# Gate matmuls by batches in the stage before the experts, weight splits on VectorE alone, slot numbers ahead of the normalisation

**Trace summary.** One profiled execution on the slowest core, in us unless ns is written; L12 is line 12 of the kernel. 1 busy time (PEld: TensorE's weight loads), 2 busy tenths in 40 slices (PEclk: granted clock), 3 DMA queues, 4 the chain that ended last, 5 costly groups with the idle time before them and its releaser, 6 DMA issues. The chain is left out here.

```text
span 2812.4 us, 41641 instructions
## 1 busy us (share of the span) xinstructions
PE 2188.7 (78%) x15624; PEld 1422.1 (51%) x15694; DVE 1672.9 (59%) x3413; ACT 1179.7 (42%) x2185; POOL 567.4 (20%) x489
## 2 busy tenths in 40 slices
PE   6993689896408999277779999995887696788677
PEld 3552157673406888234435555653555443455544
DVE  4666965468763333456666666643777642777663
ACT  2222844335232333032225555563666443566443
POOL 2110000001273455401220000001322131322052
PEclk9996689998657999578889999996998898899999
DMA  3005000100260111233321011102000001000000
GB/s 111 1 1 156 15 1 1 46 1 1 76 230 28 46 46 42 68 88 85 93 77 36 25 36 25 25 13 90 1 1 1 11 1 60 1 1 1 37 12 23
DMA packets 75074, 113.30 MB, mean 40 GB/s; under 512 B 22916, under 2 KB 59744, under 8 KB 74208
## 3 DMA queue, kind: packets, MB, share of 16 engines
q1 hardware_dynamic: 71808, 102.24, 12.1%
q0 software_dynamic: 3072, 8.39, 0.9%
HBM read 85.38 MB, written 31.20 MB: 41 GB/s over the span
## 5 line engine op out<-in xcount | busy, mean ns | idle before, releaser
L2510 DVE TENSOR_REDUCE xa_max<-psum 128x1 f32<-128x1024 f32 (+1 forms) x256 | 248.4, 988 | 132.5 <-PE psum L2420 131.9
L2591 ACT ACTIVATE xa_work<-psum 128x1024 f32<-128x1024 f32 (+1 forms) x208 | 212.7, 1023 | 188.9 <-PE psum L2443 187.0
L2458 PE MATMUL psum<-xa_work,xa_values 128*33 128x128 f32 (+1 forms) x3328 | 223.9, 277 | 0.0
L2458 PEld LDWEIGHTS psum<-xa_work,xa_values 128*33 128x33 f32 (+1 forms) x3328 | 168.1, 111 | 73.7 <-issue 70.2
L2781 PE MATMUL psum<-wqkv_l,x_hl_l 128*128 128x512 bf16 x538 | 136.9, 400 | 65.7 <-POOL x_hl_l L3041 32.9
L3147 PE MATMUL psum<-h_ch_f,w_f 128*128 128x512 bf16 (+1 forms) x556 | 135.1, 397 | 34.3 <-issue 13.1
L1645 DVE TENSOR_SCALAR moe_raw<-psum,tile_b 128x256 f32<-128x256 f32 x184 | 78.3, 475 | 136.8 <-PE psum L1487 135.8
L1741 POOL TENSOR_TENSOR x_ch<-moe_raw,x_ch 128x512 bf16<-128x512 f32 x92 | 105.4, 1156 | 150.8 <-ACT x_ch L1701 148.7
L2443 PE MATMUL psum<-xa_query_rows,xa_key_rows 98*128 98x512 bf16 (+1 forms) x416 | 127.2, 388 | 8.4 <-ACT xa_work L2591 7.7
L1487 PE MATMUL psum<-moe_rows,moe_w 128*128 128x256 bf16 x1104 | 131.0, 277 | 3.0 <-POOL moe_rows L1737 3.0
L2420 PE MATMUL psum<-xa_key_rows,xa_query_rows 96*128 96x512 bf16 (+1 forms) x512 | 124.9, 339 | 8.8 <-ACT xa_work L2591 3.7
(11 more groups left out here) (441 smaller groups left out, 4824.0 us busy)
## 6 DMA issues: line engine op xcount, KB each, us to landing
xa_key_rows<-cross_keys SPq DMA_DIRECT2D x48, 200.1 KB, 3.4
moe_raw<-in_moe_w SPq DMA_DIRECT2D x16, 512.0 KB, 5.0
x_ch<-in_moe_w SPq DMA_DIRECT2D x16, 512.0 KB, 5.0
moe_rows<-slots_in SPq DMA_DIRECT2D x23, 256.0 KB, 2.8
slots_out<-moe_rows SPq DMA_DIRECT2D x23, 256.0 KB, 2.1
ctx_f<-in_ctxT SPq DMA_DIRECT2D x2, 2401.5 KB, 26.0
cross_keys<-xa_k_hl SPq DMA_DIRECT2D x6, 800.5 KB, 3.7
xa_ctx_f<-in_ctxT SPq DMA_DIRECT2D x4, 800.5 KB, 4.7
```

Source lines behind the costliest of these rows:

```text
L2458: ins = pe.matmul(total.ap[a * LANE:a * LANE + VC, c:c + PIECE], t["v"][b][0:rows, kt, first + a, :], exps[0:rows, a, c:c + PIECE], start= ...
L2510: v.tensor_reduce(t["maxes"][n % 2][:, qt * HU + a, part:part + 1], u.wide[:, 0:c1 - c0], AX.X, ALU.max).then_inc(*u.free)
L2591: act.activation(t["exps"][k % EXPS][0:rows], u.wide[0:rows].rearrange("p (m q) -> p m q", q=T), ACT.Exp, scale=1.0 / float(np.sqrt(np.flo ...
```

**Timings so far.**

| what | value |
|---|---|
| median of 3 runs (lowest to highest) | 2812.44 us (2810.92 to 2817.76) |
| profiled execution: its time / its span | 2813.72 us / 2812.4 us |
| busy share PE, DVE, ACT, POOL | 78%, 59%, 42%, 20% |
| last copy of the second stage starts | 730.51 us |
| gate scores read by VectorE | 747.26 us |
| counts done, normalisation starts | 762.37 us |
| slot numbers (`pair_slot_i`) | 787.80 us |
| first slot load issued | 841.08 us |
| first transpose of a slot starts | 843.83 us |
| low parts on GpSimd | 737.0 to 783.0 us, 12 of about 2.1 us |

**Computes.**

```python
x = _layernorm(x + _L0_attn_ref(x, ...))
x = _layernorm(x + _L0_xattn_ref(x, ctx_768, ...))    # "second stage", ends in a two-layer FFN
x = _layernorm(x + _L0_ffn_ref(x, ...))               # the experts
...
def _L0_ffn_ref(x, Wg, gamma, beta, W1, b1, W2, b2):
    E, K, D, F = (8, 2, 256, 1024)
    scores = xf @ Wg
    w, idx = jax.lax.top_k(scores, K)
    w = jax.nn.softmax(w, axis=-1)
    xhat = (xf - mu) * jax.lax.rsqrt(var + EPS)
    normed = xhat[None, :, :] * gamma[:, None, :] + beta[:, None, :]
    h = jax.nn.relu(jnp.einsum('end,edf->enf', normed, W1) + b1[:, None, :])
    out = jnp.einsum('enf,efd->end', h, W2) + b2[:, None, :] + xf[None, :, :]
    cw = jnp.sum(w[..., None] * jax.nn.one_hot(idx, E, dtype=w.dtype), axis=1)
    y = jnp.einsum('ne,end->nd', cw, out)
```

**Change tried.** The gate matmuls move into the end of the second stage: a batch's sixteen are queued on TensorE after its `x_ch` is there, those of batches 0 and 1 after output tiles 9 and 13, those of batch 2 after tile 15 and ahead of the last transposes, those of batch 3 behind them. The gate's weights are loaded at the start of the stage. VectorE computes all 32 low parts, in portions of 4, 4, 4 and 20 between its other work. The statistics of the normalisation stay ahead of the slot numbers, the normalised rows come after them, and GpSimd waits for one tile at a time. ScalarE's exponential moves behind its last cast.

```diff
--- before.py
+++ after.py
@@ -760,6 +760,8 @@
         use = m.banks(steps, (4, 5, 6, 7))
         for part in range(2):
             use.update(m.banks([p for plan in plans for p in plan if p[0] == "score" and p[3] == part], (2 * part,)))
+        t["wg"] = sb("moe_wg", [P, HALVES, NE])
+        nc.sync.dma_start(t["wg"][:], m.dram["moe_wg"].rearrange("(h p) e -> p h e", p=P)).then_inc(*s.g_loaded.up(16))
         with ExitStack() as ctx:
             in_ctx = lambda name, shape, dt=F32: sb(name, shape, dt, ctx)
             big = in_ctx("ctx_f32", [P, KEYS + B * KT * P])
@@ -796,6 +798,7 @@
                     bitnet_attention_dve(m, s, t, use, layer, plans[layer])
                     bitnet_attention_act(m, s, t, use, layer, plans[layer])
                     settle(m, [use["later", layer, ITEMS - 1].done, use["turn", layer, ITEMS - 1, 2].done])
+        gate = t["gate"] = Use(m, 0)
         with ExitStack() as ctx:
             in_ctx = lambda name, shape, dt=F32: sb(name, shape, dt, ctx)
             t.update(qf=in_ctx("fused_q8", [P, HALVES, NTOK], BF16), qavg=in_ctx("avg_q8", [P, HALVES * B], BF16),
@@ -806,6 +809,7 @@
             bitnet_ffn_dve(m, s, t, use)
             bitnet_ffn_act(m, s, t, use)
             settle(m, [use["channels", B - 1, h].done for h in range(HALVES)])
+    return gate
 
 
 def peak_pe(m, s, t, use, nth, slot):
@@ -1203,14 +1207,33 @@
         for ft in range(8):
             ins = pe.matmul(u.ap[:, 0:D], t["qh"][:, ft, tile * P:(tile + 1) * P], t["q_f2"][:, ft, :], start=ft == 0, stop=ft == 7)
         ins.then_inc(*u.fill)
+        if tile % 4 == 1 and tile > 8:
+            gate_pe(m, s, t, use, tile // 4 - 2)
         if tile % 4 == 3 and tile > 4:
             g = tile // 4 - 1
             pe.wait_ge(*s.normed(TPB * g + TPB))
             for h in range(HALVES):
                 turn_pe(m, use["channels", g, h], m.x_tok, g, h)
+    gate_pe(m, s, t, use, B - 2)
     pe.wait_ge(*s.normed(TILES))
     for h in range(HALVES):
         turn_pe(m, use["channels", B - 1, h], m.x_tok, B - 1, h)
+    gate_pe(m, s, t, use, B - 1).then_inc(*t["gate"].fill)
+
+
+def gate_pe(m, s, t, use, g):
+
+    pe, u = m.nc.tensor, t["gate"]
+    for h in range(HALVES):
+        pe.wait_ge(*use["channels", g, h].done)
+    if g == 0:
+        pe.wait_ge(*u.empty)
+        pe.wait_ge(*s.g_loaded(16))
+    for tile in group(g):
+        for h in range(HALVES):
+            ins = pe.matmul(u.ap[:, tile * NE:(tile + 1) * NE], m.x_ch[:, h, tile * P:(tile + 1) * P], t["wg"][:, h, :],
+                            start=(h == 0), stop=(h == 1))
+    return ins
 
 
 def bitnet_ffn_dve(m, s, t, use):
@@ -1441,14 +1459,6 @@
 
 def experts_pe(m, s, t, use, plan):
     pe = m.nc.tensor
-    u = use["gate",]
-    pe.wait_ge(*s.g_loaded(32))
-    pe.wait_ge(*u.empty)
-    for tile in range(TILES):
-        for h in range(HALVES):
-            ins = pe.matmul(u.ap[:, tile * NE:(tile + 1) * NE], m.x_ch[:, h, tile * P:(tile + 1) * P], t["wg"][:, h, :],
-                            start=(h == 0), stop=(h == 1))
-    ins.then_inc(*u.fill)
     u = use["place",]
     line = lambda a: a.rearrange("p t e -> p (t e)")
     before, every = t["seen"][0][:, EARLY - 1:EARLY + TILES - 1, :], t["seen"][0][:, EARLY + TILES - 1, :]
@@ -1460,8 +1470,8 @@
     pe.matmul(u.ap[:, TILES * NE:(TILES + 1) * NE], m.const("ones"), every, start=True, stop=True).then_inc(*u.fill)
     pe.wait_ge(*s.owned(1))
     owner = {}
-    pe.wait_ge(*s.low_pool(POOL_PIECES))
-    pe.wait_ge(*s.low_dve(PIECES - POOL_PIECES))
+    pe.wait_ge(*s.lowered(PIECES))
+    pe.wait_ge(*s.g_loaded(16))
     for step in plan:
         kind, j = step[:2]
         u = use[step]
@@ -1523,6 +1533,14 @@
     sc, gate, top, gsum, chosen, seen = (t[n] for n in ("sc", "gate", "top", "gsum", "chosen", "seen"))
     for n in range(2):
         v.memset(seen[n][:, 0:EARLY, :], 0.0).then_inc(*s.padded.up())
+
+    def lower(first, end):
+
+        for p in range(first, end):
+            src, high, low = piece(t, p)
+            v.wait_ge(*s.split_high(p + 1))
+            v.tensor_tensor(low, src, high, ALU.subtract).then_inc(*s.lowered.up())
+
     u = use["gate",]
     v.wait_ge(*u.full)
     v.tensor_copy(sc[:], u.ap[:, 0:TILES * NE].rearrange("p (t e) -> p t e", e=NE)).then_inc(*u.free)
@@ -1553,7 +1571,13 @@
         v.wait_ge(*s.v_step.now())
         v.tensor_tensor(b, a[:, EARLY:, :], a[:, EARLY - back:EARLY + TILES - back, :], ALU.add).then_inc(
             *(s.counted if back == 8 else s.v_step).up())
-    norm_dve(m, s, 1, m.x_tok, t["hat"], range(TILES))
+    lower(0, 4)
+    for i in range(TILES):
+        v.bn_stats(m.stats[:, i, :], m.x_tok[:, i, :]).then_inc(*s.v_step.up())
+    v.wait_ge(*s.v_step.now())
+    for i in range(TILES):
+        v.bn_aggr(m.mv[:, i, :], m.stats[:, i, :]).then_inc(*s.variance.up())
+    lower(4, 8)
 
     u = use["place",]
     count, base, place = t["count"], t["base"], t["place"]
@@ -1579,6 +1603,14 @@
     v.tensor_reduce(t["slot"][:], spread, AX.X, ALU.add).then_inc(*s.v_step.up())
     v.wait_ge(*s.v_step.now())
     v.tensor_copy(t["slot_i"][:], t["slot"][:]).then_inc(*s.addressed.up())
+    v.wait_ge(*s.deviation(1))
+    v.reciprocal(m.rstd[:, 0:TILES], m.std[:, 0:TILES]).then_inc(*s.v_step.up())
+    v.wait_ge(*s.v_step.now())
+    for i in range(TILES):
+        v.tensor_scalar(t["hat"][:, i, :], m.x_tok[:, i, :], m.mv[:, i, 0:1], m.rstd[:, i:i + 1],
+                        ALU.subtract, ALU.mult).then_inc(*s.normed.up())
+        if i % 4 == 3:
+            lower(8 + i // 4, 9 + i // 4)
 
     owner = t["owner"]
     tall = m.x_ch[:, 0, 0:SLOTS * NE].rearrange("p (j e) -> p j e", e=NE)
@@ -1603,10 +1635,7 @@
         v.wait_ge(*s.v_step.now())
         v.tensor_reduce(t[name][:], picked, AX.X, ALU.add).then_inc(*s.v_step.up())
 
-    for p in range(POOL_PIECES, PIECES):
-        src, high, low = piece(t, p)
-        v.wait_ge(*s.split_high(p + 1))
-        v.tensor_tensor(low, src, high, ALU.subtract).then_inc(*s.low_dve.up())
+    lower(12, PIECES)
 
     v.wait_ge(*s.top_exp(1))
     v.wait_ge(*s.v_step.now())
@@ -1672,16 +1701,14 @@
         act.wait_ge(*raw_loaded(s, p)(16 * (p // RAWS + 1)))
         act.copy(high, src).then_inc(*s.split_high.up())
 
-    split(0)
-    split(1)
-    act.wait_ge(*s.top_shifted(1))
-    act.activation(t["sc"][:], t["sc"][:], ACT.Exp).then_inc(*s.top_exp.up())
-    for p in range(2, 6):
+    for p in range(6):
         split(p)
     act.wait_ge(*s.variance(TILES))
     act.activation(m.std[:], m.mv[:, :, 1], ACT.Sqrt, bias=m.eps[:, 1:2]).then_inc(*s.deviation.up())
     for p in range(6, PIECES):
         split(p)
+    act.wait_ge(*s.top_shifted(1))
+    act.activation(t["sc"][:], t["sc"][:], ACT.Exp).then_inc(*s.top_exp.up())
     for step in plan:
         kind, j = step[:2]
         u = use[step]
@@ -1720,14 +1747,10 @@
 
 def experts_pool(m, s, moved, t):
     g = m.nc.gpsimd
-    for p in range(POOL_PIECES):
-        src, high, low = piece(t, p)
-        g.wait_ge(*s.split_high(p + 1))
-        g.tensor_tensor(low, src, high, ALU.subtract).then_inc(*s.low_pool.up())
     g.wait_ge(*s.addressed(1))
-    g.wait_ge(*s.normed(TILES))
     g.wait_ge(*m.slots.filled(16 * 3))
     for tile in range(TILES):
+        g.wait_ge(*s.normed(tile + 1))
         for k in range(PAIRS):
             to = bass.IndirectOffsetOnAxis(ap=t["slot_i"][:, k, tile:tile + 1], axis=0)
             g.indirect_dma_start(m.dram["slots_in"], to, t["hat"][:, tile, :], None).then_inc(*moved.scattered.up(16))
```

More of the change, by code:

```diff
@@ L737, in bitnet @@
         s = m.signals("w_loaded ctx0_loaded ctx1_loaded f_loaded v_step zeroed peak summed scaled ternary scaled_in quantized "
-                      "averaged q_summed shifted biased variance deviation normed")
+                      "averaged q_summed shifted biased variance deviation normed g_loaded")
         plans = [attention_plan(layer) for layer in range(2)]
@@ L1305 @@
 RAWS = 4
-POOL_PIECES = 12
 EARLY = 8
@@ L1329, in fill_slots, with experts @@
         m.nc.sync.dma_start(m.dram["slots_in"][a:a + n, :], m.dram["x"][0:n, :]).then_inc(*m.slots.filled.up(16))
-def experts(m):
+def experts(m, gate):
     nc = m.nc
@@ L1336, in experts @@
         t = dict(w1=sb("moe_w1", [P, NE, 2, HALVES, FF], BF16), w2=sb("moe_w2", [P, NE, 2, 8, D], BF16),
-                 wg=sb("moe_wg", [P, HALVES, NE]), b2=m.rows[0:NE, ROW_AT["b_att0"][0]:ROW_AT["b_att0"][0] + D],
+                 b2=m.rows[0:NE, ROW_AT["b_att0"][0]:ROW_AT["b_att0"][0] + D],
                  sc=sb("gate_scores", [P, TILES, NE]), gate=sb("gate_w", [P, TILES, NE]), top=sb("gate_top", [P, TILES]),
@@ L1357, in experts @@
         s = m.signals("g_loaded raw0_loaded raw1_loaded raw2_loaded raw3_loaded padded v_step top_shifted top_exp gated counted "
-                      "variance deviation normed split_high low_pool low_dve addressed owned x0_loaded x1_loaded x2_loaded "
```

(13 more changed lines are left out.)

**Effect.** New time over old: 0.9965, so close to no change.

The changed kernel takes 2803.52 us (median of 6 runs, 2801.8 to 2806.18) against 2812.43 us (6 runs, 2810.92 to 2817.76): ratio 0.9965, 95% interval [0.9952, 0.9978], so 8.9 us or 0.3% faster by the medians. The profiled execution has a span of 2803.2 us.

What follows compares the result with a forecast made beforehand. Where the change acts TensorE bounds nothing, idle 79 us behind one chain from gate scores to first slot load. Scatter start 3 + 6.7 + 16.2 - 0.6 - 9.8 = 15.5 us earlier, scatter 1 us longer; gain 15 us, 2797.5 us, range 2789 to 2805.

Steps and rivals of the forecast that it cites:

- Computing the gate scores by batches inside the second stage: End of second stage, TensorE: scores some 3 us earlier, not 10, as batches 0 and 1 each cost about 2.8 us.
- The rest of the gate step: Gate matmuls, 13.8 us in one piece, become batches of 3.45 us; two batches still follow the last normalised tile.
- The comparisons and counts: VectorE's comparisons and running counts after the scores: lose about 6.7 us with GpSimd silent.
- The normalised rows: VectorE before the slot numbers: 16.2 us off, about 0.6 back; eight weight pieces at 1.23 us put 9.8 back.
- The scatter: GpSimd's 32 issues, 51.3 us before: 1 us more, with four more weight pieces on VectorE beside it.
- The strongest way to the other side: Scatter issues stretch to 2.4 us each (77 us) beside denser VectorE: first transpose near 854, time about 2823 us.
- The weights: Second chain, on VectorE: ends together with the scatter, about 828 us, the moved exponential keeping VectorE until 830.5.
- The first transpose of a slot: TensorE, start of the slots: from 843.8 to near 829 us, with the slots after it unchanged.

Runs made afterwards that it cites:

- another trace with the same gate code: Changed kernel with the low parts of weight pieces 0 to 7 back on GpSimd; 2807.46 us, ratio 0.9980 to the kernel before.
- the seven traces: One trace each of the kernel before (2812.43 us), the changed kernel (2803.52 us) and the five experiments, which are edits of the changed kernel.

**Why the prediction was right in direction and range, and too large in its gain.**

Forecast were 2797.5 us, range 2789 to 2805, a gain of 15 us. Measured are 2803.5 us and a gain of 8.9 us. The median lies 1.5 us inside the upper end of the range, and one execution of six, at 2806.2 us, outside it: the range held narrowly. The main cause of the gain is that GpSimd no longer splits weights (computes what their cast to bf16 leaves) while VectorE works on the way to the scatter; with the splits moved to VectorE alone the kernel took 2803.4 us, ratio 0.9963 against 0.9965 for the whole change. Computing the slot numbers ahead of the normalised rows adds about 5 us by the traces, and the gate matmuls in batches gain nothing. In the traces, counted from an unchanged instruction ahead of all this, the first slot transpose moves from 153.6 us to 146.2 with the splits alone, 140.8 with the slot numbers first too, 141.9 with the gate batches too. The last 1.1 us are within what traces with the same gate code differ by, 2.0 us.

Step by step:

- Computing the gate scores by batches inside the second stage was to bring them 3 us earlier. This step failed. The forecast saw that batches 0 and 1 hold back two output tiles each where VectorE has no slack, and priced it at 2.8 us a batch. VectorE waited 5.7 us behind batch 0 and 4.3 behind batch 1, 10.0 us in all. The scores came 1.4 us later, a miss of 4.4 us. In another trace with the same gate code the waits were 7.5 us and the scores 0.5 us earlier than before, still 2.5 short. With the misses the other way that follow, 0.7 us behind the scores and 1.0 in the scatter, the 14.5 us forecast at the first slot become 11.8; 11.7 were measured.
- Why the batches were that dear can be read from TensorE's timeline. A batch's matmuls need both halves of its `x_ch`, and VectorE copies one of them, so TensorE stood 2.7 us idle until 717.4 us; in the kernel before it began tile 10 at 715.3 us, behind ScalarE's copy alone. Its granted clock was 1.00 from 713 to 717 us and 0.50 from 717.4 to 720.9 (1.2 GHz of 2.4), so sixteen gate matmuls took 3.6 us, and the tile matmuls behind them 3.4 us per sixteen instead of 1.9. With the same matmuls queued behind the last output tile, the waits for output tiles fell from 10.0 to 0.4 us and the kernel took 2792.5 us, ratio 0.9930 [0.9914, 0.9947]. That settles the place of these matmuls, ahead of tiles that VectorE waits for, as the cause. How the 10.0 us divide between the wait for the copy and the clock was not tried; in the trace with 7.5 us the clock under the two pieces was higher, 0.69 and 1.00 instead of 0.50 and 0.84, and the difference of 2.5 us is an estimate, from these two traces, of what that much clock is worth.
- The rest of the gate step held: from batch 2's copy to the scores it is 10.7 us instead of 18.9, 8.2 us less, where 3 us net and twice 2.8 us of waits imply 8.6.
- The comparisons and counts were to lose 6.7 us beside a silent GpSimd. They lost 6.6 (15.1 to 8.5 us). With the splits of eight weight pieces given back to GpSimd they took 18.4 us, and the kernel 2807.5 us. VectorE saved 9.1 us of its own work and paid 12.8 in slowed operations. A piece on GpSimd is therefore not free for VectorE even though GpSimd has nothing else to do. The Trainium skill, "SBUF — State Buffer", section "Who interferes with whom", says that a VectorE instruction in a two-port mode or with two SBUF inputs and a GpSimd instruction that reads SBUF exclude each other, that the one issued second waits until the first is done, and that on this chip tensor_reduce does not contend. The traces agree: 2.2 us beside GpSimd for a tensor_scalar and a tensor_tensor on 128x128 that take 0.22 and 0.28 us without it, 1.22 us for the reduction either way.
- The normalised rows were to leave the path, 16.2 us off, 0.6 back, and eight weight pieces of 9.8 us to take their place. Measured from the scores to the first scatter, 41.0 became 27.8 us: 13.2 against a forecast of 12.5. The comparisons gave 6.6 of it, and the rows, with a short wait and a reciprocal, 16.9; the pieces cost 9.1, and GpSimd started 1.2 us later behind the slot numbers than before. Most of the 16.2 us was GpSimd's doing and not the normalisation's: placed ahead of the slot numbers again in the changed kernel, the rows took 5.3 us and delayed the scatter by 4.9. The forecast booked all of it under the order; by cause most belongs to the splits.
- The scatter was to be 1 us longer. It is 51.35 us long, and was 51.34; over the seven traces it took 48.9 to 53.0, so a term of 1 us cannot be judged on one trace. The strongest way to the other side, scatter issues stretched to 2.4 us each, did not come.
- The weights were to end together with the scatter, near 828 to 830 us. They did end together, at 831.8 against a first transpose at 833.0 us; from the slot numbers to the last piece 56.0 us were forecast and 56.1 measured. With batches 0 and 1 behind the last output tile, when the scores came 9.7 us earlier both moved along, since the pieces too wait for the scores.
- The first transpose of a slot was forecast 14.5 us earlier and came 11.7 earlier from the unchanged instruction, 10.9 by the clock of the two traces. Of the 11.7, 0.9 us were lost ahead of that instruction and 1.6 behind the first transpose, in a stretch that differs by 2.5 us over the seven traces; no cause is claimed for either.

**What to carry to other kernels.**

Work that is taken off an otherwise idle GpSimd can pay even when the busy engine has to do it: look for the same VectorE instruction at two durations, and at what GpSimd did beside the slow one. Matmuls put into a stage that has idle TensorE time are free only where no consumer waits for what is queued behind them; put them behind the last tile that another engine needs, and count what they themselves wait for. Where executions differ by as much as the effect, count from an unchanged instruction just ahead of it.

**What the runs showed of the hardware.**

A scatter issue of GpSimd that begins while VectorE runs a tensor_tensor ended 0.82 to 0.86 us after that instruction did, wherever this made it longer than the 0.96 us of an undisturbed issue. Two from the kernel before, VectorE first, the issue under it:

```profile
791.69 2.79 DVE L1602 TENSOR_TENSOR x_ch<-x_ch,cols 128x1472 f32<-128x1472 f32 x1
...
809.05 1.23 DVE L1609 TENSOR_TENSOR moe_w<-x_ch,moe_w 128x1024 bf16<-128x1024 f32 x1 [1.08 <-issue]
```

```profile
792.34 2.99 POOL L1733 DMA_INDIRECT slots_in<-moe_rows,pair_slot_i  x1 [0.30 <-issue]
...
809.11 2.00 POOL L1733 DMA_INDIRECT slots_in<-moe_rows,pair_slot_i  x1 [0.31 <-issue]
```

The first ends at 795.33 us, VectorE's operation at 794.48; the second at 811.11 and 810.28. Beside the reduction of 1.69 us that follows on line 1604 an issue took 0.96 us. It is no rule without exceptions: in the changed kernel an issue that began in the same instant as the tensor_tensor of 2.85 us, at 790.22 us, took 0.96 us, and its first issue, 2.26 us long, ended 1.04 us after the one it ran beside. No run varied this alone, so it is a reading of the traces.

What a gate matmul cost followed TensorE's granted clock: 32 of them took 3.64 us straight behind transposes at a granted clock of 0.99, and 16 took 3.55 us at 0.50 after 0.73 us of idle time, in the kernel with batches 0 and 1 behind the last tile.
